# Two weight loads of 118 and 114 partitions, cut into four: 112 partitions each, and the last 6 and 2

**Profile.** One profiled execution on the slowest core, in us unless ns is written; L12 is line 12 of the kernel. 1 busy time (PEld: TensorE's weight loads), 2 busy tenths in 40 slices (PEclk: granted clock), 3 DMA queues, 4 the chain that ended last, 5 costly groups with the idle time before them and its releaser, 6 DMA issues.

```text
span 652.9 us, 14105 instructions
## 1 busy us (share of the span) xinstructions
PE 614.6 (94%) x4104; PEld 552.4 (85%) x4104; DVE 478.2 (73%) x1206; ACT 422.6 (65%) x1054; POOL 426.8 (65%) x463
## 2 busy tenths in 40 slices
PE   7789888999999999999999999999999999999985
PEld 4578776899999998999999998999999999887874
DVE  6368666577787777778777778777778777777885
ACT  3532334777777877777787777787777787444432
POOL 3670676887669766688667867778667875288500
PEclk9989999899999999999999999999999999999998
DMA  5999943677665676566565676556666412222201
GB/s 176 252 361 334 338 153 108 218 209 227 187 210 175 187 217 200 185 213 181 196 205 183 188 221 194 176 191 199 204 214 190 154 42 66 74 80 84 74 30 41
DMA packets 77630, 116.46 MB, mean 178 GB/s; under 512 B 6856, under 2 KB 48776, under 8 KB 77576
## 3 DMA queue, kind: packets, MB, share of 16 engines
q1 hardware_dynamic: 74504, 107.42, 52.7%
q0 software_dynamic: 3072, 8.39, 4.0%
HBM read 86.69 MB, written 29.10 MB: 177 GB/s over the span
## 4 chain that ended last, share of the span: by engine, by line
PE 57%; DVE 15%; SPq 9%; issue 6%; ACT 5%; POOL 5%; DMA 2%; DVEq 0%; ACTq 0%
PE bank L574 47%; DVE probT_r L1321 6%; POOL x_slots L512 5%; SPq L362 5%; PE bank L810 3%; PE bank L800 2%; SPq L330 2%; ACT probT_r L989 2%; DMA x_slots<-zeros 2%; DVE hT_r L1400 1%; DVE acc L1360 1%; PE bank L801 1%; PE bank L790 1%; DVE xT_r L1407 1%; PE bank L789 1%
## 5 line engine op out<-in xcount | busy, mean ns | idle before, releaser
L524 POOL TENSOR_TENSOR wup_r<-wup,wup_r 128x704 fp32r<-128x704 f32 x91 | 154.9, 1703 | 87.8 <-ACT wup_r L1035 87.8
L574 PE MATMUL bank<-xnT_r,wqk_r 128*128 128x512 f32 x384 | 102.8, 403 | 4.8 <-DVE oT_r L1338 2.5
L574 PE MATMUL bank<-wup_r,xT_r 128*128 128x352 f32 x546 | 106.2, 329 | 0.0
L574 PEld LDWEIGHTS bank<-wup_r,xT_r 128*128 128x128 f32 x546 | 88.0, 189 | 2.1
L574 PEld LDWEIGHTS bank<-xnT_r,wqk_r 128*128 128x128 f32 x384 | 68.6, 188 | 20.1 <-issue 7.1
L531 POOL TENSOR_TENSOR wdn_lo<-wdn,wdn_r 128x256 fp32r<-128x256 f32 x91 | 67.4, 740 | 26.2 <-ACT wdn_r L1043 23.3
L574 PE MATMUL bank<-kT_r,qT_r 128*128 128x256 f32 (+2 forms) x384 | 78.7, 332 | 1.2 <-DVE probT_r L1321 1.2
L970 ACT ACTIVATE prob<-bank,nmaxs 128x128 f32<-128x128 f32 (+3 forms) x128 | 66.7, 525 | 17.4 <-DVE nmaxs L1309 17.0
L574 PE MATMUL bank<-probT_r,v_r 128*128 128x256 f32 (+2 forms) x390 | 73.2, 328 | 3.0 <-DVE probT_r L1321 1.8
L1035 ACT ACTIVATE wup_r<-wup 128x704 fp32r<-128x704 f32 x91 | 72.7, 800 | 3.7 <-issue 3.7
L574 PEld LDWEIGHTS bank<-probT_r,v_r 128*128 128x128 f32 x390 | 61.8, 195 | 7.5 <-DVE probT_r L1321 2.0
(11 more groups left out here) (159 smaller groups left out, 1375.8 us busy)
## 6 DMA issues: line engine op xcount, KB each, us to landing
wup<-w_up SPq DMA_DIRECT2D x91, 352.0 KB, 3.4
wdn<-w_down SPq DMA_DIRECT2D x91, 256.0 KB, 3.4
x_t<-x_slots SPq DMA_DIRECT2D x45, 256.0 KB, 2.7
y_slots<-y_sb SPq DMA_DIRECT2D x45, 256.0 KB, 2.5
x_slots<-zeros SPq DMA_DIRECT2D x11, 768.0 KB, 8.0
wqk_in<-w_qk SPq DMA_DIRECT2D x16, 257.0 KB, 3.5
x_slots<-zeros SPq DMA_DIRECT2D x5, 640.0 KB, 8.1
wv_in<-w_v SPq DMA_DIRECT2D x8, 256.0 KB, 4.1
```

Source lines behind the costliest of these rows:

```text
L524: pool.tensor_tensor(wup_r[:, LO, s % SPLITS, :], wup[:, s % RING, :], value(wup_r[:, HI, s % SPLITS, :]), ALU.subtract).then_inc(e_up, 1)
L574: ins = pe.matmul(out_, stationary(a), moving(b), start=first and m == 0, stop=last and m == 2)
```

**Timings so far.**

| | before |
|---|---|
| time, median of 3 runs | 654.45 us (652.58 to 656.01) |
| time of the profiled execution | 654.65 us |
| its span | 652.9 us |
| TensorE matmuls, busy | 614.6 us (94%) |
| VectorE, busy | 478.2 us (73%) |
| GpSimd, busy | 426.8 us (65%) |
| ScalarE, busy | 422.6 us (65%) |
| hardware DMA queue, share of 16 engines | 52.7% |
| granted TensorE clock, mean | 0.988 |

**Task.**

```python
def _L0_ffn_ref(hidden_states, gate_w, shared_gate_w, w13, w2, se_gate_up_w, se_down_w):
    x = hidden_states.reshape(-1, H)                    # 1024 tokens of 256
    gu = x @ se_gate_up_w.T
    I_sh = se_down_w.shape[1]                           # 704
    shared = jax.nn.silu(gu[:, :I_sh]) * gu[:, I_sh:] @ se_down_w.T
    shared = shared * jax.nn.sigmoid(x @ shared_gate_w.T)
    probs = jax.nn.softmax((x @ gate_w.T).astype(jnp.float32), axis=-1)
    weights, sel = jax.lax.top_k(probs, TOP_K)          # 4 of 60
    ...
    return (shared + sparse).reshape(orig_shape)

xn = _layernorm(x, axis=-1)
x = x + _L0_attn_ref(xn, ...) + _L0_ffn_ref(xn, ...)
```

**Modification.** Each of the two loads is cut along its partitions, at 112. All four add 16 to the same semaphore when they land, so ScalarE waits for 64 in place of 32. The bytes and their places are the same.

```diff
-            sp.dma_start(sedn_in[:, 0:5, :], se_down[0:5 * CW, :].rearrange("(c p) n -> p c n", p=CW)).then_inc(ld_sedn, 16)
-            sp.dma_start(sedn_in[0:I_SH - 5 * CW, 5, :], se_down[5 * CW:I_SH, :]).then_inc(ld_sedn, 16)
+
+            down = se_down[0:5 * CW, :].rearrange("(c p) n -> p c n", p=CW)
+            for rows in (slice(0, 112), slice(112, CW)):
+                sp.dma_start(sedn_in[rows, 0:5, :], down[rows]).then_inc(ld_sedn, 16)
+            for rows in (slice(0, 112), slice(112, CHUNK_COLS[5])):
+                sp.dma_start(sedn_in[rows, 5, :], se_down[5 * CW + rows.start:5 * CW + rows.stop, :]).then_inc(ld_sedn, 16)
...
             def sedn_high(k):
-                act.wait_ge(ld_sedn, 32)
+                act.wait_ge(ld_sedn, 64)
```

**Forecast.** After the early waits the prediction took TensorE as the bound, keeping its lead. Its terms, 3.9 + 3.6 + 1.5 = 9 us, gave about 645.5 us, between 640.5 and 650.

**Effect.** Run time went down by 1.2%.

The changed kernel takes 645.71 us (median of 4 runs, 644.95 to 649.87) against 654.62 us before (4 runs): a ratio of 0.9876, 95% interval 0.9849 to 0.9904, so 8.9 us less. The profiled executions have spans of 643.4 and 652.9 us, 9.5 us apart.

A forecast was written before the change was run, and what follows sets the result against it.

The forecast's parts named there:

- the spread: From 10 to 17 us: the 118-partition load seems spread over two DMA engines of 16; 112 partitions should use all sixteen.
- The way to slower: In the load queue: small remainder transfers spread badly, hold it longer than 13 us, fills start later; about 658 us, slower 0.02.
- The first wait: Shared experts: ScalarE's 4.92 us wait for the late load delays TensorE by 3.94 us; without it, about 4 us earlier.
- the low end of its range: 640.5 us, which adds clock lost before 60 us.
- The second wait, for the token tiles: TensorE at its first token tile, 111 to 115 us: its wait of 3.57 us goes entirely, the rest being slack.
- The clock behind that wait: The 10 us after the token tile wait: clock 0.83, held at full, gives back about 1.5 us.
- The queue's advance: SyncE's queue: stall falls to about 1 us, queue moves up some 11 us, zero fills land some 10 us earlier.

**Why the prediction was right in its mechanism, and where a size was off.**

**The cause.** The load of 118 partitions ran on two DMA engines of 16, and while it did, the issue behind it in SyncE's queue stood for 13.08 us, and everything behind that came late. From 10 to 17 us the DMA share was 0.14 at 45 GB/s before, and 1.09 at 308 GB/s after. The prediction inferred the spread from that one share; the runs confirm it. With the same loads cut at 59 and 57 partitions, the share fell to 0.07, the queue stalled for 28 us in all, and the kernel took 668.14 us. With the large load alone cut at 112 it took 646.15 us against 645.71 with both cut, so the gain comes from the 118-partition load, and the stall shown at the 114-partition load was time that this issue stood behind it. The way to slower that the prediction named, remainders of 6 and 2 partitions that hold the queue themselves, did not come: all four issues together took 1.67 us.

The Trainium skill, "DMA: Bandwidth & Descriptors", section "Why a DMA increments its semaphore by 16 and not by 1", states that a transfer uses the largest number of engines, up to 16, that divides the size of the slowest dimension of more than one in both of its access patterns. By that rule 118 partitions get 2 engines, 112 get 16 and 59 get 1; the shares of 0.14 (2.2 of 16) and 0.07 (1.1) agree for 118 and 59. The traces also record each step by which the DMA engines raise the loads' semaphore, sixteen for each load of 128 partitions that stands ahead of these: they hold 8 such steps before, 40 after, 8 with the cut at 59 and 57, and 28 with the large load alone cut at 112 (apart from the one step that a load on fewer than 16 engines shows as its issue ends). The rule gives the same: 2 for 118 and 6 for 114; 16, 6, 16 and 2 after; 1, 1, 3 and 3; 16, 6 and 6. So the spread of 112 partitions over sixteen engines agrees as well.

One agreement in the prediction was luck. It set the stall of 13.08 us beside the 13 us that 590 KB take at 45 GB/s, as if the issue behind waited for the whole load. But the loads ahead of it landed only by 10.3 us, and when the stall ended, at 17.33 us, the trace has some 360 of the load's 590 rows of 1 KB moved; ScalarE's wait for the weights ended at 26.38 us, nine us after the queue had moved on. What ends the stall is not shown.

**The forecast of the time**, 645.5 us, stood on three terms, 3.9, 3.6 and 1.5 us. The measured ones, by TensorE's lead at the same instruction, are 4.7, 3.7 and 0.8 us, and 0.3 us behind. That the sum came within 0.2 us of the measured time is partly luck: the first term was 0.8 us too small and the third 0.7 us too large.

- *The first wait: a term that was too small.* The prediction put down 3.9 us for TensorE's wait in the shared experts, caused by weights that ScalarE had to wait 4.92 us for. The wait fell from 3.94 to 0.41 us, 3.5 us, and a later wait for GpSimd's low parts grew from 2.08 to 2.53 us, which leaves 3.1 us. Most of the rest of the 4.7 us is clock: the same matmuls, from the first chunks' to the bias matmul, kept TensorE busy for 45.37 us before and 43.88 us after, 1.5 us less. The granted clock fell to half (1.2 of 2.4 GHz) for 3.41 us twice in that stretch before, from 29.98 and from 43.63 us, and once after, from 40.08 us. The time at half clock that is gone began half a us after the wait of 3.94 us had ended, and with it about 1.7 us of full clock (an estimate: half of 3.41). The prediction left this to the low end of its range, where it belonged in the sum.
- *The second wait, for the token tiles: right.* It was forecast to go entirely, 3.57 us, with slack over. It went. The token loads were issued at 99.73 us in place of 112.08; with the 2.7 us that they took to land before, the first was there at about 102.4 us (an estimate), 4 us before TensorE came for it.
- *The clock behind that wait: the right size, but half of it was lost again.* The clock was 0.83 from 115 to 125 us before, a mean of the two levels of 2.4 and 1.2 GHz: it was at half for 3.41 us from 115.31 us, half a us after the wait for the token tile had ended. The prediction expected 1.5 us back. The clock was 1.00 afterwards, as forecast, and by the next pair of token transposes TensorE's lead had grown by 1.6 us, from 8.43 to 10.02 us. Then TensorE, no longer late, came to a wait of 0.58 us for VectorE's low part of the attention's values, which the kernel before did not have, and the lead fell to 9.20 us. The prediction put this new wait at nothing; of the 1.6 us 0.8 were left.
- *The queue's advance: larger than forecast, without effect.* The zero fills were to start 11 us and land 10 us earlier; it was 13.0 and, by the start of the scatters, 13.2. Of the 13.0, 11.8 us are the earlier end of the stall (5.56 in place of 17.37 us); the issues from there to the zero fills took 8.3 us in place of 9.4. In the kernel before, the DMA engines ran below their rate even after the queue had moved on (178 GB/s from 17 to 22 us and 261 from 22 to 27, against 350 from 17 to 22 after); that this made those issues longer is not shown. The surplus is slack.

**What the sum hid.** The terms look independent and are not. With the weights early but the zero fills held back until they landed at 69.6 us, the kernel took 654.79 us against 654.13 before: the shared experts were 3.57 us ahead, and all of it went into a wait of 7.03 us for the token tile. With the zero fills early and the weights late, 4.0 us were gained. So the two waits together gave 8.9 us, the second alone 4.0, the first alone nothing. The first is worth something only because the second went too. The prediction counted the advance of 4 us in TensorE's arrival against the 10 us of the fills, and so its sum holds.

**Open.** Which engines the loads ran on is not seen in the traces, nor what ends the stall of an issue behind such a load. Whether 6 or 14 engines would have done for the large load was not tried; 112 partitions is the one count here that freed the queue from it.

**What to carry to other kernels.**

Look at the DMA share while one load runs alone: 0.14 or 0.07 of 16 engines is a load on two or on one, and the issue that shows the long duration is the one behind it. Cut such a load so that nearly all of its bytes go with a partition count that spreads, as 112 of 118 did here; a cut at half made it worse. Before adding up waits that a late load causes, ask what else arrives at the point where the lead must hold: a lead that runs into the next late transfer is worth nothing.

**What the runs showed of the hardware that was not expected.**

Two loads on one engine each did not use two engines. With the large load cut at 59, two loads of 295 KB were issued one behind the other. The second was issued by 17.3 us and the first landed only at 23.2, and the share stayed at 0.07 and the rate at 22 to 23 GB/s from 10 to 31 us, so that cutting in half doubled the time in place of keeping it. The Trainium skill, "DMA: Bandwidth & Descriptors", section "Why a DMA increments its semaphore by 16 and not by 1", states that a hardware-generated transfer takes the lowest-numbered of the core's 16 engines; two loads of 59 partitions would then share the same one, and the unchanged share agrees.
